# The closing of a cross attention written out with its sum in PSUM, and a third of the combine marks on VectorE

**Profiler page.** One profiled execution on the slowest core, in us unless ns is written; L12 is line 12 of the kernel. 1 busy time (PEld: TensorE's weight loads), 2 busy tenths in 40 slices (PEclk: granted clock), 3 DMA queues, 4 the chain that ended last, 5 costly groups with the idle time before them and its releaser, 6 DMA issues. The chain is left out here.

```text
span 1356.5 us, 27666 instructions
## 1 busy us (share of the span) xinstructions
PE 1126.4 (83%) x10230; PEld 886.8 (65%) x10231; DVE 1002.2 (74%) x2450; ACT 866.7 (64%) x1624; POOL 589.5 (43%) x572
## 2 busy tenths in 40 slices
PE   6748998855596679999979999999999827888886
PEld 3327776745435557777758888888888615666664
DVE  5937777666766659999955777777767737999996
ACT  5528888831154658888855666666666506888885
POOL 3967777722008723333330000000000066899994
PEclk9869999956598979999989999999999958999998
DMA  4000000001000020000000000000000000000000
GB/s 105 1 6 1 2 2 2 2 6 36 12 1 1 0 56 1 2 2 2 2 11 17 1 1 2 1 1 1 1 1 1 1 6 1 9 9 10 9 17 16
DMA packets 23222, 12.23 MB, mean 9 GB/s; under 512 B 8778, under 2 KB 22774, under 8 KB 23094
## 3 DMA queue, kind: packets, MB, share of 16 engines
q1 hardware_dynamic: 22518, 10.49, 3.2%
q10 hardware_dynamic: 576, 0.00, 0.0%
HBM read 8.39 MB, written 2.10 MB: 8 GB/s over the span
## 5 line engine op out<-in xcount | busy, mean ns | idle before, releaser
L1721 POOL TENSOR_TENSOR xattn_rstd<-xattn_ve,pow_half 128x1 f32<-128x1 f32 x32 | 17.6, 549 | 343.4 <-DVE xattn_ve L1952 343.4
L1915 DVE TENSOR_REDUCE xattn_negmax<-psum 128x4 f32<-128x308 f32 x128 | 61.2, 478 | 98.5 <-PE psum L1788 98.5
L838 POOL TENSOR_SCALAR xattn_sc<-xattn_sc 128x616 f32<-128x616 f32 x64 | 111.6, 1743 | 45.9 <-DVE xattn_sc L1113 45.9
L1856 ACT ACTIVATE xattn_uv<-psum 128x616 f32<-128x616 f32 x124 | 84.7, 683 | 41.4 <-PE psum L1765 41.4
L1861 ACT ACTIVATE xattn_sc<-xattn_sc 128x308 f32<-128x308 f32 x128 | 58.9, 460 | 64.3 <-DVE xattn_sc L1922 60.6
L1765 PE MATMUL psum<-ctxT,xattn_at 96*128 96x154 f32 x512 | 89.6, 297 | 1.5 <-DVE xattn_bt L1964 1.4
L1100 DVE TENSOR_REDUCE attn_negmax<-psum 128x8 f32<-128x1024 f32 x64 | 77.8, 1215 | 16.6 <-PE psum L915 16.6
L1788 PE MATMUL psum<-xattn_uv,xT 128*128 128x308 f32 x256 | 87.6, 423 | 0.9 <-DVE xattn_uv L1967 0.9
L1765 PE MATMUL psum<-ctxT,xattn_bt 96*128 96x154 f32 x512 | 87.9, 294 | 0.0
L1049 ACT ACTIVATE attn_pT<-psum 128x1024 f32<-128x1024 f32 x64 | 65.3, 1020 | 33.3 <-PE psum L933 33.3
L933 PE MATMUL psum<-ident,xattn_sc 128*77 128x128 f32 x512 | 71.1, 282 | 18.1 <-ACT xattn_sc L1044 17.7
(11 more groups left out here) (332 smaller groups left out, 3393.7 us busy)
## 6 DMA issues: line engine op xcount, KB each, us to landing
x<-in_x_dram SPq DMA_DIRECT2D x8, 256.0 KB, 4.5
out_dram<-x SPq DMA_DIRECT2D x8, 256.0 KB, 2.8
front_cin<-in_ctx_dram SPq DMA_DIRECT2D x4, 231.0 KB
w_gate<-in_L_ffn_w_gate_dram SPq DMA_DIRECT2D x1, 512.0 KB, 4.5
w_up<-in_L_ffn_w_fc_dram SPq DMA_DIRECT2D x1, 512.0 KB, 6.9
w_down<-in_L_ffn_w_proj_dram SPq DMA_DIRECT2D x2, 256.0 KB, 5.9
xattn_wq<-in_L_xattn_Wq_dram SPq DMA_DIRECT2D x1, 512.0 KB, 3.8
xattn_wo<-in_L_xattn_Wo_dram SPq DMA_DIRECT2D x1, 512.0 KB, 7.2
```

What stands on the lines that cost most here:

```text
L838: nc.gpsimd.tensor_scalar(sc[:, u % 4, :, :], sc[:, u % 4, :, :], 0.0, None, ALU.min).then_inc(capped, 1)
L1856: nc.scalar.activation(uv[:, n % 2, :, :, 2 * nk * j:2 * nk * (j + 1)], core.psum[:, bank:bank + 2, 0:WIDE].rearrange("p u (b k) -> p u b ...
L1915: nc.vector.tensor_reduce(negmax[:, u % 2, :], scores(u), X_AXIS, ALU.max, negate=True).then_inc(max_step, 1)
```

**Starting point.**

- median of 3 runs: 1358.7 us (1355.85 to 1360.07)
- the profiled execution: 1359.29 us, span 1356.5 us
- TensorE busy: 1126.4 us, 83% of the span
- VectorE busy: 1002.2 us, 74%
- ScalarE busy: 866.7 us, 64%
- GpSimd busy: 589.5 us, 43%
- mean granted TensorE clock: 0.922
- first to last instruction of the first cross attention: about 86 to 278 us
- of its closing: about 278 to 331 us
- of the combining: about 410 to 476 us

**Computes.**

```python
x = _layernorm(x + _L0_attn_ref(...))          # mingru, two layers
x = _layernorm(x + _L0_xattn_ref(x, ctx_768, ...))
x = _layernorm(x + _L0_ffn_ref(...))           # 16 experts, top 2
# three more blocks of the same form: attn, xattn (16 heads of 64), ffn

def _L0_xattn_ref(query, key_value, Wq, bq, Wk, bk, Wv, bv, Wo, bo):   # 32 x 128 x 128, 32 x 77 x 96
    q, k, v = ...                              # 16 heads of 8
    attn = jnp.clip(einsum('bhqd,bhkd->bhqk', q, k) * scale, -CLAMP, CLAMP)
    attn = jax.nn.softmax(attn, axis=-1)
    attn = jnp.where(jnp.any(jnp.isnan(attn)), 1.0 / Nkv, attn)
    x = jnp.einsum('bhqk,bhkd->bqhd', attn, v).reshape(B, Nq, Cq)
    return x @ Wo + bo

def _collect(eo_b, ei_b, pos_b, tk_b):         # the end of the experts block
    out = eo_b[ei_b, pos_b]
    return jnp.sum(tk_b[..., None] * out, axis=1)
```

**Patch.** The general closing is replaced by one of its own, unrolled. TensorE multiplies x by the identity into the same PSUM as the projection; bn_stats and the normalising read PSUM. Normalising moves from VectorE to ScalarE and writes x itself. The output bias is added to x, batch by batch, by GpSimd in the attention, and the means of the values are made there by VectorE and TensorE. In the combining VectorE makes every third first mark.

```diff
-def build_close(core, name, wo=None, v_bias=None, v_bias_by_batch=None, out_bias=None, turned=False, nan_guard=None, last=False):
...
+def build_close1(core, w_out, b_value, vmean, recip_all):
+    nc = core.nc
+    O_BANK, Y_BANK, X_BANK, GUARD_BANK = 0, 2, 5, 7
+    NY = 3
+    with Stage(core, "close1") as st:
+        oT = st.sb("oT", [C, 3, GB, T])
+        stats = st.sb("stats", [T, 2, GB, 6])
+        mv = st.sb("mv", [T, NY, GB, 2])
+        ve = st.sb("ve", [T, 2, GB])
+        rstd = st.sb("rstd", [T, NY, GB])
+        offset = st.sb("offset", [T, NY, GB])
+        eps = st.sb("eps", [T, GB])
+        w_o = st.sb("w_o", [C, C])
+        b_v = st.sb("b_v", [C, 1])
+        rsum = st.sb("rsum", [T, 2])
+        isnan = st.sb("isnan", [T, 1])
+        mask = st.sb("mask", [T, 1], U32)
+        loaded, eps_ready, o_turned, oT_copied, oT_final, y_ready, stat_done, mv_done, ve_done, rstd_done, offset_done = (st.sem(n) for n in (
+            "loaded", "eps_ready", "o_turned", "oT_copied", "oT_final", "y_ready", "stat_done", "mv_done", "ve_done", "rstd_done", "offset_done"))
+        x_done, x_turned, xT_done, guard_step, guard_sum = (st.sem(n) for n in ("x_done", "x_turned", "xT_done", "guard_step", "guard_sum"))
+        STEPS = NG + 5
+
+        def group(n):
+            return slice(n * GB, (n + 1) * GB)
+
+        def bank(k, n, count):
+            return core.psum[:, k + n % count, :].rearrange("p (g t) -> p g t", g=GB)
+
         with nc.Block() as block:
             @block.sync
             def _(sp):
+                sp.dma_start(w_o[:, :], w_out).then_inc(loaded, 16)
+                sp.dma_start(b_v[:, :], col(b_value)).then_inc(loaded, 16)
 
             @block.gpsimd
             def _(pool):
                 st.clear_retired(pool)
+                nc.gpsimd.memset(eps[:, :], EPS).then_inc(eps_ready, 1)
+                for n in range(NG):
                     pool.wait_ge(ve_done, n + 1)
+                    if n >= NY:
+                        pool.wait_ge(x_done, GB * (n - NY + 1))
+                    nc.gpsimd.tensor_tensor(rstd[:, n % NY, :], ve[:, n % 2, :], core.pow_half[:, :], ALU.pow).then_inc(rstd_done, 1)
 
             @block.tensor
             def _(pe):
+                def turn_branch(n):
+                    if n >= 2:
+                        pe.wait_ge(oT_copied, n - 1)
                     for j in range(GB):
+                        mm = nc.tensor.transpose(core.psum[:, O_BANK + n % 2, j * T:(j + 1) * T], core.branch[:, n * GB + j, :], core.ident[:, :])
+                    mm.then_inc(o_turned, 1)
+
+                def project(n):
+                    if n >= NY:
+                        pe.wait_ge(x_done, GB * (n - NY + 1))
+                    pe.wait_ge(oT_final, n + 1)
                     for j in range(GB):
+                        y = core.psum[:, Y_BANK + n % NY, j * C:(j + 1) * C]
+                        nc.tensor.matmul(y, core.ident[:, :], core.x[:, n * GB + j, :], start=True, stop=False)
+                        mm = nc.tensor.matmul(y, oT[:, n % 3, j, :], w_o[:, :], start=False, stop=True)
+                    mm.then_inc(y_ready, 1)
+
+                def turn_x(n):
+                    pe.wait_ge(x_done, GB * (n + 1))
+                    if n >= 2:
+                        pe.wait_ge(xT_done, n - 1)
                     for j in range(GB):
+                        mm = nc.tensor.transpose(core.psum[:, X_BANK + n % 2, j * T:(j + 1) * T], core.x[:, n * GB + j, :], core.ident[:, :])
+                    mm.then_inc(x_turned, 1)
+
+                turn_branch(0)
+                pe.wait_ge(guard_step, 1)
+                nc.tensor.matmul(core.psum[:, GUARD_BANK, 0:1], core.ones[:, :], rsum[:, 0:1], start=True, stop=True).then_inc(guard_sum, 1)
+                turn_branch(1)
+                pe.wait_ge(loaded, 32)
+                for t in range(STEPS):
+                    if t < NG:
+                        project(t)
+                    if t + 2 < NG:
+                        turn_branch(t + 2)
+                    if 0 <= t - 3 < NG:
+                        turn_x(t - 3)
 
             @block.scalar
             def _(act):
+                act.wait_ge(loaded, 32)
+
+                def copy_oT(n):
+                    act.wait_ge(o_turned, n + 1)
+                    if n >= 3:
+                        act.wait_ge(y_ready, n - 2)
+                    nc.scalar.activation(oT[:, n % 3, :, :], bank(O_BANK, n, 2), ACT.Identity, bias=b_v[:, :]).then_inc(oT_copied, 1)
+
+                def normalise(n):
+                    act.wait_ge(offset_done, n + 1)
+                    for j in range(GB):
+                        nc.scalar.activation(core.x[:, n * GB + j, :], core.psum[:, Y_BANK + n % NY, j * C:(j + 1) * C], ACT.Identity,
+                                             bias=offset[:, n % NY, j:j + 1], scale=rstd[:, n % NY, j:j + 1]).then_inc(x_done, 1)
+
+                def copy_xT(n):
+                    act.wait_ge(x_turned, n + 1)
+                    nc.scalar.activation(core.xT[:, group(n), :], bank(X_BANK, n, 2), ACT.Identity).then_inc(xT_done, 1)
+
+                copy_oT(0)
+                copy_oT(1)
+                for t in range(STEPS):
+                    if t + 2 < NG:
+                        copy_oT(t + 2)
+                    if 0 <= t - 2 < NG:
+                        normalise(t - 2)
+                    if 0 <= t - 3 < NG:
+                        copy_xT(t - 3)
 
             @block.vector
             def _(dve):
+                def blend(n):
+                    dve.wait_ge(oT_copied, n + 1)
+                    nc.vector.copy_predicated(oT[:, n % 3, :, :], mask[:, :].rearrange("p (a b) -> p a b", a=1).broadcast_to([C, GB, T]),
+                                              vmean[:, group(n)].rearrange("p (g a) -> p g a", a=1).broadcast_to([C, GB, T])).then_inc(oT_final, 1)
+
+                def statistics(n):
+                    dve.wait_ge(y_ready, n + 1)
                     for j in range(GB):
+                        nc.vector.bn_stats(stats[:, n % 2, j, :], core.psum[:, Y_BANK + n % NY, j * C:(j + 1) * C]).then_inc(stat_done, 1)
+                    dve.wait_ge(stat_done, GB * (n + 1))
+                    for j in range(GB):
+                        nc.vector.bn_aggr(mv[:, n % NY, j, :], stats[:, n % 2, j, :]).then_inc(mv_done, 1)
+                    dve.wait_ge(mv_done, GB * (n + 1))
+                    nc.vector.tensor_tensor(ve[:, n % 2, :], mv[:, n % NY, :, 1], eps[:, :], ALU.add).then_inc(ve_done, 1)
+
+                def offsets(n):
                     dve.wait_ge(rstd_done, n + 1)
+                    if n >= NY:
+                        dve.wait_ge(x_done, GB * (n - NY + 1))
+                    nc.vector.scalar_tensor_tensor(out=offset[:, n % NY, :], in0=mv[:, n % NY, :, 0], scalar=-1.0, in1=rstd[:, n % NY, :],
+                                                   op0=ALU.mult, op1=ALU.mult).then_inc(offset_done, 1)
+
+                nc.vector.tensor_reduce(rsum[:, 0:1], recip_all[:, :, :].rearrange("p b h -> p (b h)"), X_AXIS, ALU.add).then_inc(guard_step, 1)
+                dve.wait_ge(eps_ready, 1)
+                dve.wait_ge(guard_sum, 1)
+                nc.vector.tensor_copy(rsum[:, 1:2], core.psum[:, GUARD_BANK, 0:1]).then_inc(guard_step, 1)
+                dve.wait_ge(guard_step, 2)
+                nc.vector.tensor_tensor(isnan[:, :], rsum[:, 1:2], rsum[:, 1:2], ALU.not_equal).then_inc(guard_step, 1)
+                dve.wait_ge(guard_step, 3)
+                nc.vector.tensor_copy(mask[:, :], isnan[:, :]).then_inc(guard_step, 1)
+                dve.wait_ge(guard_step, 4)
+                blend(0)
+                blend(1)
+                for t in range(STEPS):
+                    if t < NG:
+                        statistics(t)
+                    if t + 2 < NG:
+                        blend(t + 2)
+                    if 0 <= t - 1 < NG:
+                        offsets(t - 1)
...
+                     close_v_bias=None, last=False, residual_bias=None, value_mean=None):
...
             weights += [(w_o[:, :], close_wo_load)]
+        if residual_bias is not None:
+            b_out = st.sb("b_out", [T, C])
+            weights += [(b_out[:, :], row(residual_bias).broadcast_to([T, C]))]
+            biased_x = st.sem("biased_x")
+        if value_mean is not None:
+            b_v, csum = st.sb("b_v", [C, 1]), st.sb("csum", [CC, B])
+            weights += [(b_v[:, :], col(value_mean[1]))]
+            csum_done, mean_turned, mean_done = (st.sem(n) for n in ("csum_done", "mean_turned", "mean_done"))
         n_load = len(weights)
...
+                def add_out_bias(b):
+                    nc.gpsimd.tensor_tensor(core.x[:, b, :], core.x[:, b, :], b_out[:, :], ALU.add).then_inc(biased_x, 1)
+                if residual_bias is not None:
+                    pool.wait_ge(loaded, 16 * n_load)
                 if mixed:
...
                         cap(t, 1)
```

(126 more changed lines are left out.)

73 lines of the change are left out of this document (removed).

**After the run.** Run time went down by 1.0%.

The changed kernel takes 1345.1 us (median of 4 runs, 1342.49 to 1347.58), the kernel before 1359.4 us (median of 4); the ratio is 0.9896, with a 95% interval of 0.9861 to 0.993. It is faster by 1%. The four times after fall into two pairs, near 1342.7 and 1347.5; the profile is of the lower pair, so its intervals sum to 15.8 us less where the medians differ by 14.3. The profiled execution after took 1342.49 us with a span of 1340.7.

The account below looks back on a forecast made before the run. The prediction took TensorE at a clock of about 0.7 to bound the closing and VectorE the combining. Closing -8, next stage -1, combining -7, attention +1: 1358.7 became about 1344 us, range 1333 to 1354.

Parts of the forecast that it names:

- forecast 8 us shorter: Closing of the first cross attention: 282 + 8 x 4.5 + 5 of tail = 323 against 331, minus 8 us.
- ping-pong of three engines: Old closing: no engine full, VectorE, ScalarE and TensorE alternate, about 5.6 us for each of eight groups.
- TensorE's load at a granted clock of 0.7 as the new limit: New closing: TensorE needs 6.3 us a group at the low clock, 3.1 high, so 4.5 at about 0.7.
- 3.5 forecast: Closing: first projection about 3.5 us earlier, without the sum over the context and the load of the bias.
- a denser TensorE would hold a higher clock: Closing: the granted clock, 0.64 before, should hold about 0.7 with a denser TensorE.
- The microsecond that the next stage was to gain: Stage after the closing: leaving the closing at a higher clock may give it about 1 us.
- forecast 7 us shorter: Combining: from 55 us to say 48, minus 7 us.
- the exchange: Combining: GpSimd loses 10 marks of 1.435 us, 14 us; VectorE gains 10 of 0.47, about 5.
- VectorE would become the limit: Combining: VectorE, busy 38.15 of 55 us, becomes the limit, near 43 plus waits, say 48 us.
- forecast 1 us longer: Attention: two more loads before it can start, plus 1 us.
- fit into GpSimd's gaps: Attention: the bias additions fit into GpSimd's idle time.
- The way to slower: Clock low throughout the closing, ending 6 us later, and VectorE gives back the combining's gain: about 1365 us; slower 0.03.

**Why the total came out as forecast, and its terms did not.**

The change writes the closing of the first cross attention out with its sum in PSUM, normalises on ScalarE, moves the bias and the means into the attention, and gives VectorE a third of the combining's first marks. It was forecast at 1344 us and measured at 1345.1 (before 1359.4). That the total holds is luck in part, because errors cancel. Term by term:

**The closing: forecast 8 us shorter, measured 13.6 (53.6 to 40.0).** The forecast read the old closing as a ping-pong of three engines with none full, and that holds: VectorE, the busiest, worked 41.6 of 53 us. (Its 5.6 us a group has the tail spread over the groups; the middle groups followed each other after 5.0 to 6.1 us.) It then took TensorE's load at a granted clock of 0.7 as the new limit, 4.5 us a group for all eight groups. That is the step that failed. The clock was 0.89 in the closing, and TensorE was busy 26.3 of 39.4 us. The second and third group followed after 3.7 and 2.2 us, and then four groups ran 4.6 to 4.7 us apart, because each projection waits for the normalising three groups back, the branch's turning stands behind the projection, ScalarE's copy waits for the turning, and the next normalising stands behind the copy. With only the turning put ahead of the projection the closing took 34.2 us and the kernel 1337.2. That 4.5 and 4.66 lie close together is chance. The first projection came 3.85 us earlier after the attention's end, against 3.5 forecast: 1.2 us came with the bias's load alone, the other 2.7 when the sum over the context and its weights' load, and ScalarE's copy of the branch, were gone together.

**The main cause of the measured gain** is the closing, 13.6 of the 15.8 us between the two profiled executions: 3.85 us by the earlier first projection, the rest by less time from group to group. The old closing's middle groups took 5.0 to 6.1 us, and where TensorE ran at the lower clock and GpSimd got in the way 5.36, on a circle of their own: ScalarE's copy of the turned branch, VectorE's masked copy (1.51 us, held up by GpSimd's bias addition), TensorE's projection and the next turning behind it (2.08 and 1.06 us at the lower clock), and ScalarE's next copy. VectorE was nearly full, but in such a group it waited 0.6 us for that copy. The change took the hold-up out of the masked copy, turns each branch two groups ahead, which opens this circle by the program's order of waits, and takes copies off VectorE. The two largest jobs that it takes off VectorE, the sum and the normalising, gave nothing in the order as it stands, because of the circle described above: with both back on VectorE the closing took 37.4 us and the kernel 1339.9, less than the changed kernel. Its VectorE was full at 3.75 us a group. (With both back and the turning put ahead as well, no kernel was run.) The steps between the old closing and the new, each row as measured in a kernel of its own:

| step | closing, us |
|---|---|
| kernel before | 53.6 |
| loops written out | 51.7 |
| and the bias addition moved to the attention | 47.6 |
| and written anew: turning two groups ahead, deeper buffers, no copy of the branch on ScalarE, context sum moved (not told apart) | 42.2 |
| and no copies of x and of the means on VectorE | 37.4 |
| and sum on TensorE, normalising on ScalarE: the changed kernel | 40.0 |
| and the turning ahead of the projection (not part of the change) | 34.2 |

The sizes hold for this order of the steps; in another order they may share out differently. In the fourth row the first projection comes 2.65 us earlier (4.40 us after the last division instead of 7.05); what the order, the buffers and the clock give of the rest was not tried separately. VectorE's busy time is the same in the third and the fourth row, 35.5 us.

The bias's move counts for more than GpSimd's own time: VectorE's masked copy took 1.51 us when it started under GpSimd's addition and 0.73 otherwise. With the addition moved and the rest of the old closing kept, but its loops written out, all masked copies took 0.73 us and a group 4.57 us instead of 5.36.

**TensorE's clock.** The forecast that a denser TensorE would hold a higher clock is not what carried the gain: without the identity products TensorE was busy 20.1 of 37.4 us and the granted clock was still 0.84. The clock itself did rise, from 0.63 in the old closing, and had a price there: in the old closing with the bias addition moved a group took 4.57 us while TensorE ran at the lower clock and 4.02 when it ran at the higher. How much of the gain comes from this, and what raised the clock, stays open. The microsecond that the next stage was to gain from it did not come. The granted clock is 0.50 in the routing's matmuls before and after, and the stretch from the closing to the combining is 1.8 us longer in the profiled execution, because the router's weights landed later (the first matmul comes 3.5 us after the last xT copy, against 1.8 before). Nothing shows that this is the change's doing: the kernel with all first marks on GpSimd has the same closing and started after 1.9 us. What decides it stays open.

**The combining: forecast 7 us shorter, measured 5.2 (66.4 to 61.1); with all marks back on GpSimd it took 66.2.** The direction and the exchange were right: GpSimd lost ten marks of 1.435 us, VectorE took ten of 0.436. That VectorE would become the limit was not: it is busy 44.3 of 61.2 us and still waits 9.3 us for first marks (16.0 before). GpSimd's marks queue behind its power, which waits for VectorE's variance: GpSimd stood idle 16.3 us before the powers, 8.1 before the change. So part of the 14 us taken from GpSimd came back as waits inside its own order.

**The attention: forecast 1 us longer, measured 2.6.** Two more loads put the first projection 1.5 us later; the load of the bias alone made it 1.4 with the rest of the old kernel kept (5.55 us from the front's end against 4.18). From the first projection on the attention takes 1.0 us more. The bias additions of 0.455 us do fit into GpSimd's gaps, but not without a trace: VectorE's small clipping before them takes 246 ns on average instead of 170, and ScalarE's wait for GpSimd's cap grew from 7.1 to 15.4 us. Five other kernels with the same additions took 0.1 to 0.9 us more there than the kernel before, so this last microsecond is near what one execution differs from another.

**The way to slower**, a clock that stays low in the closing and a combining that gives all back, did not happen: 0.89 and -5.2 us.

**What to carry to other kernels.**

Before moving work off the busiest engine of a stage, look at its waits, however short: a wait of 0.6 us in every group showed that VectorE, nearly full, was not what ended last. Then list what else it does per group: here two copies, and a meeting with GpSimd, together outweighed the two operations whose move looked like the point of the change. After such a move, follow one group round all engines' orders, as waits on freed buffers can close a circle through instructions that have nothing to do with each other; putting the turning ahead of the projection was worth 5.7 us of the closing. When a queue is relieved of work, look at what the rest of it waits for, since in-order waits keep what the load gives back.

**What the runs showed of the hardware.**

- VectorE's masked copy (fp32, 128 x 512, mask and means spread out by stride) can stop for GpSimd. With only the loops of the old closing written out, GpSimd's addition ran from 298.20 to 299.46 us; the masked copy started at 298.53 and ended at 300.05, that is 0.59 us after the addition, where it takes 0.73 us alone. It looks blocked until the addition ends rather than slowed. The Trainium skill, page "SBUF — State Buffer", section "Who interferes with whom", says of VectorE's 2-port modes that the first to issue has the shared ports for the whole instruction and the other blocks fully. The trace looks the same here; in which mode the masked copy runs is not shown by any run. Even a copy of 128 x 4 values took 1.01 us instead of 0.16 in that place.
- The other way round as well: GpSimd's power on 128 x 4 values took 1.39 us in the changed closing, where VectorE's masked copy starts just before it, and 1.04 us in the kernel that gives two copies back to VectorE, where the means are copied first and the masked copy is issued just after the power. That masked copy took 0.74 us, so the power did not hold it up as the addition does.
- The granted clock and TensorE's busy share, itself larger at a lower clock for the same work, did not go together: 0.89 at 67% busy (changed closing), 0.84 at 54% (sum back on VectorE), 0.63 at 55% (old closing), and 0.50 in the routing, where TensorE is busy almost without a gap (12.80 of 13 us in the changed kernel).
